# Second wave of a mixture of experts: two experts over all tokens, six over tokens sorted into 13 tiles

**Profile.** The page is one execution under the profiler, slowest core; times in us unless marked ns, Lnnn a source line. Parts: engine busy times, 40 slices in busy tenths (PEclk is TensorE's granted clock), DMA queues, the critical chain, the costliest instruction groups (busy, mean ns, idle before and its releaser), DMA issues.

```text
span 231.9 us, 4790 instructions
## 1 busy us (share of the span) xinstructions
PE 216.2 (93%) x1818; PEld 161.3 (70%) x1818; DVE 134.4 (58%) x441; ACT 108.5 (47%) x234; POOL 30.8 (13%) x57
## 2 busy tenths in 40 slices
PE   0799999999997999999999998999999998999894
PEld 0674666766676576868685676656667776999894
DVE  4888865666969666573852438724555255455311
ACT  4787395453552553427185243344344645003362
POOL 0702000042203312020140000400010112040000
PEclk9999999999999999999999999999999999999999
DMA  6999400000000341000000000000000000020011
GB/s 187 335 408 427 175 3 0 0 3 0 3 0 4 24 27 7 0 0 3 1 0 3 0 0 0 4 0 3 0 3 1 3 0 0 4 90 3 11 34 48
DMA packets 15165, 10.51 MB, mean 45 GB/s; under 512 B 10799, under 2 KB 13983, under 8 KB 14632
## 3 DMA queue, kind: packets, MB, share of 16 engines
q1 hardware_dynamic: 15143, 10.22, 14.1%
HBM read 9.37 MB, written 0.53 MB: 43 GB/s over the span
## 4 chain that ended last, share of the span: by engine, by line
PE 79%; DVE 12%; ACT 2%; DMA 2%; issue 2%; POOL 1%; SPq 0%; ACTq 0%; DVEq 0%
PE ps_s L272 19%; PE ps_a L272 16%; PE ps_o L478 11%; PE ps_o L374 10%; PE ps_t L272 8%; PE ps_t L265 7%; PE ps_o L272 4%; PE ps_t L649 3%; DMA x<-in_x 2%; DVE st L1043 1%; DVE mx L1122 1%; DVE x L1268 1%; DVE lin L1108 1%; ACT lin L865 1%; PE ps_s L278 1%
## 5 line engine op out<-in xcount | busy, mean ns | idle before, releaser
L877 ACT ACTIVATE p<-ps_s 103x768 f32<-103x768 f32 x32 | 25.9, 811 | 33.4 <-PE ps_s L272 33.4
L1122 DVE TENSOR_REDUCE mx<-ps_a 128x8 f32<-128x616 f32 x31 | 24.7, 798 | 20.2 <-PE ps_a L272 19.9
L478 PEld LDWEIGHTS ps_o<-moe,p 128*128 128x128 f32 x256 | 30.6, 192 | 5.3 <-issue 5.1
L478 PE MATMUL ps_o<-moe,p 128*128 128x128 f32 x256 | 31.3, 276 | 0.3 <-DVE x L1268 0.3
L1268 DVE SCALAR_TENSOR_TENSOR x<-ps_o,cw,x 128x128 f32<-128x128 f32 x64 | 18.0, 344 | 19.0 <-PE ps_o L478 18.9
L374 PE MATMUL ps_o<-p,vm 103*36 103x128 f32 x384 | 27.1, 277 | 0.0
L374 PEld LDWEIGHTS ps_o<-p,vm 103*36 103x36 f32 x384 | 18.9, 112 | 7.1 <-issue 6.7
L1022 ACT ACTIVATE q<-ps_o,mb 128x128 f32<-128x128 f32 x32 | 9.1, 368 | 21.5 <-PE ps_o L272 14.9
L896 ACT ACTIVATE p<-ps_s 128x1024 f32<-128x1024 f32 x8 | 8.2, 1025 | 18.7 <-PE ps_s L272 18.7
L724 POOL TENSOR_SCALAR nin<-mv 128x4 f32<-128x4 f32 (+2 forms) x14 | 3.1, 223 | 103.1 <-DVE mv L1046 96.3
L725 POOL TENSOR_TENSOR rstd<-nin,neghalf 128x4 f32<-128x4 f32 (+3 forms) x17 | 15.5, 913 | 1.4
(11 more groups left out here) (180 smaller groups left out, 355.7 us busy)
## 6 DMA issues: line engine op xcount, KB each, us to landing
tw<-in_tw SPq DMA_DIRECT2D x2, 2048.0 KB, 14.7
moe<-in_moe SPq DMA_DIRECT2D x2, 1024.0 KB, 9.0
x<-in_x SPq DMA_DIRECT2D x1, 512.0 KB, 5.3
base<-in_base SPq DMA_DIRECT2D x2, 256.0 KB, 8.1
attn<-mb_row SPq DMA_DIRECT2D x1, 512.0 KB, 3.7
out<-x SPq DMA_DIRECT2D x8, 64.0 KB, 1.5
w<-in_w SPq DMA_DIRECT2D x1, 384.0 KB, 5.8
mw<-in_ctx SPq DMA_DIRECT2D x1, 308.0 KB
```

The lines of the kernel that those rows point to most:

```text
L478: ins = pe.matmul(p[:, k * D:(k + 1) * D], hT[:, n % 2, c, k * TOK:(k + 1) * TOK], moe2[:, n % E0, c, :], start=(c == 0), stop=(c == CK0 - 1))
L877: act.activation(p32[0:CH, n % PRING, :, :], bank(key)[0:CH, :, 0:NC * TOK], ACT.Exp).then_inc(bank_free(key), 1)
L1122: dve.tensor_reduce(mx[:, b % 3, a, :].rearrange("t (r c) -> t r c", r=SIDES)[:, :, 32:32 + HG], bank(key)[:, :, 0:KEYS].rearrange("t r (h ...
```

**Old kernel.**

| what | value |
|---|---|
| median of 3 runs | 233.83 us (233.44 to 234.49) |
| the profiled execution | 233.75 us, span 231.9 us |
| PE (TensorE) busy | 216.2 us, 93% of the span |
| DVE (VectorE) busy | 134.4 us, 58% |
| ACT (ScalarE) busy | 108.5 us, 47% |
| POOL (GpSimd) busy | 30.8 us, 13% |
| chain that ended last | PE 79%, DVE 12%, ACT 2%, DMA 2% |
| granted TensorE clock | 0.998 |

**Computes.**

```python
def L0_ffn(hidden_states, router_w, w1, w2):       # 8 x 128 tokens of 128, E = 8 experts, F = 256
    flat = hidden_states.reshape(-1, H)
    gate_probs = softmax(flat @ router_w)
    topk_w, topk_idx = top_k(gate_probs, 2)        # two experts for each token
    topk_w = topk_w / clip(topk_w.sum(-1), 1e-9)
    cw = zeros((T, E)).at[arange(T)[:, None], topk_idx].add(topk_w)
    h = silu(einsum('td,edf->etf', flat, w1))
    y = einsum('etf,efd->etd', h, w2)
    return einsum('etd,te->td', y, cw)

x = x + tanh(g_xattn[0]) * L0_xattn(layernorm(x), ctx)   # quantised attention, 16 heads
x = x + tanh(g_ffn[0]) * L0_ffn(layernorm(x))
x = x + tanh(g_xattn[1]) * L1_xattn(layernorm(x), ctx)   # plain attention, 16 heads, 77 keys
x = x + tanh(g_ffn[1]) * L1_ffn(layernorm(x))            # feed-forward with weights mixed per sequence
```

**Change tried.** In the second wave only experts 0 and 1 are computed over all 512 tokens (10 expert steps in place of 16). The choices of experts 2 to 7 are sorted. TensorE counts, for every token, how many tokens before it chose each expert; VectorE makes a slot for each choice, each expert beginning a new tile of 128 slots (13 tiles at most); choices of experts 0 and 1 get slots aside. GpSimd scatters the tokens' normalised rows into HBM by eight indirect transfers, SyncE loads each tile's expert number into a register and with it the expert's weights (256 KB for a tile), and then the rows. Each tile is turned, put through its expert and stored; eight indirect gathers bring each token its two results, and VectorE adds them in steps 3 and 6 of the second attention. For that the second wave's routing is done earlier (quantisation ahead of expert 0's sum, router product in expert 3). The first wave's queries and the first three maxima of the second attention stand between the experts and the tiles; the second wave's queries are made in two halves in steps 5 and 9 of that attention. The second attention looks three steps ahead, as the first does. The expert weights lie in one array by expert.

```diff
-EXPERTS = WAVES * E0
+DENSE = 2
+EXPERTS = E0 + DENSE
+TILES = 2 * WB * TOK // 128 + E0 - DENSE - 1
+SLOTS = TILES * 128
...
+TBUF, TGROUPS = 9, [0, 4, 9, TILES]
+TROWS = [0, 2, 7, TILES]
...
-AHEAD_A = [3, 4]
-TURN_M = [1, 2]
+AHEAD_A = 3
+TURN_M = 1
...
+Q1_BACK, Q1_MAKE = [3, 6], [5, 9]
...
+            def count_slots():
+                pe.wait_ge(sem("loaded_sorter"), 16)
+                pe.wait_ge(sem("seen"), 1)
+                p = open_bank(pe, "slots", "t")
+                cols = (WB + 1) * E0
+                rows_seen = seen[:, :, :].rearrange("t b e -> t (b e)")
+                pe.matmul(p[:, 0:cols], sorter[:, 0:128], rows_seen, start=True, stop=False, skip_group_check=True)
+                for b in range(1, WB + 1):
+                    ins = pe.matmul(p[:, b * E0:cols], ones[:, :], rows_seen[:, 0:cols - b * E0], start=False,
+                                    stop=(b == WB), skip_group_check=True)
+                ins.then_inc(bank_full("slots"), 1)
+            def tile_turn(j):
+                if j in TROWS:
+                    pe.wait_ge(sem(f"tile_rows{TROWS.index(j)}"), 16)
+                turn(("txT", j), "t", lambda p: [(p[:, 0:128], tile_x[:, j, :], 128)])
+            def tile_hidden(j):
+                wait_read(pe, ("txT", j))
+                if j in TGROUPS:
+                    g = TGROUPS.index(j)
+                    pe.wait_ge(sem(f"tile_weights{g}"), 16 * (TGROUPS[g + 1] - j))
+                product(("th", j), "sa"[j % 2],
+                        lambda p: [(p[:, c, 0:128], tile_w[j % TBUF][:, c * 128:(c + 1) * 128],
+                                    linT[:, WT + 128 * (j % WB):WT + 128 * (j % WB + 1)]) for c in range(CK0)])
+            def tile_out(j):
+                wait_read(pe, ("th", j))
+                p = open_bank(pe, ("ty", j), "o")
+                for c in range(CK0):
+                    ins = pe.matmul(p[:, 0:D], hT[:, j % 2, c, 0:128],
+                                    tile_w[j % TBUF][:, F0 + c * D:F0 + (c + 1) * D], start=(c == 0),
+                                    stop=(c == CK0 - 1))
+                ins.then_inc(bank_full(("ty", j)), 1)
...
+            def beside_expert(n):
+                if n == 1:
+                    turn_post0(1)
+                if n == 3:
+                    route(1)
+                if n == 4:
+                    count_slots()
             for n in range(EXPERTS):
-                expert_out(n)
-                if n == E0 + 3:
-                    scores_for_max(1, 0)
-                if n == E0 + 5:
-                    scores_for_max(1, 1)
+                expert_out(n, beside_expert)
+                if n == 1:
+                    post0(1)
                 if n + AHEAD < EXPERTS:
                     hidden(n + AHEAD)
                 if n == 2:
-                    turn_post0(1)
-                if n == 3:
-                    post0(1)
-                if n == 5:
                     turn_experts(1)
-                if n == 6:
-                    route(1)
-                if n == E0 + 1:
-                    turn_queries(1, 0)
-                if n == E0 + 2:
-                    queries(1, 0)
-                if n >= EXPERTS - 2:
-                    scores_for_max(1, n - EXPERTS + 4)
-                if n == EXPERTS - 2:
-                    turn_maxima(1, 0)
+            turn_queries(1, 0)
+            idle_products(3)
+            queries(1, 0)
+            idle_products(1)
+            scores_for_max(1, 0)
+            scores_for_max(1, 1, "s")
+            tile_turn(0)
+            tile_turn(1)
+            scores_for_max(1, 2)
+            turn_maxima(1, 0)
+            for j in range(TILES + 1):
+                if 0 < j and j + 1 < TILES:
+                    tile_turn(j + 1)
+                if j < TILES:
+                    tile_hidden(j)
+                if j:
+                    tile_out(j - 1)
             for name in ("gate1", "gate2", "tb"):
                 pe.wait_ge(sem("loaded_" + name), 16)
...
+            def tile_weights(j):
+                g = [k for k in range(3) if TGROUPS[k] <= j][-1]
+                e = sp.value_load(tile_u[0:1, j:j + 1], min_val=0, max_val=E0 - 1)
+                sp.dma_start(tile_w[j % TBUF], io["moe"][bass.ds(e, 1), :, :].rearrange("e p f -> p (e f)")).then_inc(
+                    sem(f"tile_weights{g}"), 16)
+            sp.wait_ge(sem("slots_cleared"), 16)
+            sp.wait_ge(sem("aside_cleared"), 16)
+            sp.wait_ge(sem("tile_experts"), 1)
+            for j in range(TBUF):
+                tile_weights(j)
+            sp.wait_ge(sem("scattered"), 16 * 2 * WB)
+            for g in range(3):
+                j, j1 = TROWS[g], TROWS[g + 1]
+                sp.dma_start(tile_x[:, j:j1, :], slots_in[128 * j:128 * j1, :].rearrange("(j p) d -> p j d", p=128)
+                             ).then_inc(sem(f"tile_rows{g}"), 16)
+            for j in range(TILES):
+                if j + TBUF < TILES:
+                    wait_full(sp, ("ty", j))
+                    tile_weights(j + TBUF)
+                wait_read(sp, ("ty", j))
+                sp.dma_start(slots_out[128 * j:128 * (j + 1), :], tile_y[:, j, :]).then_inc(sem("tiles_stored"), 16)
...
+            inverse_root(("rms0", 1))
             routed(0)
-            for n in range(EXPERTS):
-                if n == 0:
-                    inverse_root(("rms0", 1))
-                if n == 3:
-                    inverse_root(("moe", 1))
-                if n == 6:
-                    routed(1)
-                if n == E0 - 1:
-                    inverse_root(("q1", 0))
-                if n == E0 + 4:
-                    add_bias(0)
-            inverse_root(("q1", 1))
+            inverse_root(("moe", 1))
+            routed(1)
+            pool.wait_ge(sem("slot_rows"), 1)
+            pool.wait_ge(sem("slots_cleared"), 16)
+            for pick in range(2):
+                for k in range(WB):
+                    pool.indirect_dma_start(
+                        slots_in, bass.IndirectOffsetOnAxis(slot_u[:, pick * WB + k:pick * WB + k + 1], 0),
+                        lin[:, 1, k, :], None).then_inc(sem("scattered"), 16)
+            inverse_root(("q1", 0))
+            add_bias(0)
...
+            pool.wait_ge(sem("aside_cleared"), 16)
+            pool.wait_ge(sem("tiles_stored"), 16 * TILES)
+            for half in range(2):
+                for k in range(2 * half, 2 * half + 2):
+                    for pick in range(2):
+                        if half and k % 2 and pick:
+                            inverse_root(("q1h", 0))
+                        pool.indirect_dma_start(
+                            mid[:, pick, k, :], None, slots_out,
+                            bass.IndirectOffsetOnAxis(slot_u[:, pick * WB + k:pick * WB + k + 1], 0)).then_inc(
+                                sem(f"gathered{half}"), 16)
+            inverse_root(("q1h", 1))
...
+            squares_post(1)
+            hidden(0)
+            hidden(1)
...
+            tile_turned(0)
+            tile_turned(1)
+            for j in range(TILES):
+                if 0 < j and j + 1 < TILES:
+                    tile_turned(j + 1)
+                if j >= 2:
+                    wait_full(act, ("ty", j - 2))
+                key = ("th", j)
+                wait_full(act, key)
+                act.activation(hT[:, j % 2, :, 0:128], bank(key)[:, :, 0:128], ACT.Silu).then_inc(bank_free(key), 1)
...
+            def place_slots():
+                wait_full(dve, "slots")
+                p = bank("slots")
+                tiles_of = runs[:, 0, E0:2 * E0]
...
+                counted = p[:, 0:WB * E0].rearrange("t (b e) -> t b e", b=WB)[:, :, DENSE:E0]
+                first = runs[:, 3, E0 + DENSE - 1:2 * E0 - 1].unsqueeze(1).to_broadcast([128, WB, E0 - DENSE])
+                for pick in range(2):
+                    ins = dve.scalar_tensor_tensor(out=place_of[:, pick, :, DENSE:E0], in0=first, scalar=128.0,
+                                                   in1=counted, op0=ALU.mult, op1=ALU.add)
+                ins.then_inc(bank_free("slots"), 1)
+                wait_read(dve, "slots")
+                link(dve.tensor_tensor(chosen[:, :, :, :], oh[:, :, :, :], place_of[:, :, :, :], ALU.mult))
+                link(dve.tensor_reduce(slot_f[:, :].rearrange("t (n b) -> t n b", n=2), chosen[:, :, :, :], AX.X,
+                                       ALU.add))
+                dve.tensor_copy(slot_u[:, :], slot_f[:, :]).then_inc(sem("slot_rows"), 1)
...
+                dve.tensor_copy(tile_u[:, :], tile_f[:, :]).then_inc(sem("tile_experts"), 1)
...
+            def tile_done(j):
+                key = ("ty", j)
+                wait_full(dve, key)
+                dve.tensor_copy(tile_y[:, j, :], bank(key)[:, 0:D]).then_inc(bank_free(key), 1)
+            def add_back(half):
+                dve.wait_ge(sem(f"gathered{half}"), 16 * 4)
+                for pick in range(2):
```

(191 more changed lines are left out.)

23 lines of the change are left out of this document (12 added, 11 removed).

**After the run.** The edit cost 0.93% of the run time.

The changed kernel takes 235.9 us, the kernel before 233.83 us: ratio 1.0093 (95% interval 1.0054 to 1.0133), medians of five executions each. It is slower by 0.9%, where 1% faster was forecast. Four of the five executions of the changed kernel took 235.24 to 236.47 us at a mean granted TensorE clock of 0.998 to 1.0, the fifth 237.29 us at 0.993.

The account below looks back on a forecast made before the run. TensorE was taken to bound the kernel where the change acts. 233.8 - 21.0 + 11.5 + 2.5 + 1.5 + 0.6 + 2.0 = 230.9 us, with unseen waits 231.5 us; range 225 to 241.

Parts of the forecast that it names:

- Six dense experts: Second wave's experts: six experts over 512 tokens go, 3.5 us of TensorE's products each, 21.0 us removed, all on the path.
- queries and first maxima standing alone: Formerly interleaved with experts: TensorE now waits for ScalarE's copies and VectorE's maxima, +2.5 us.
- counting products: Added TensorE products that count the tokens before each token by expert, +0.6 us.
- The tiles: 13 tiles of five 0.11 us passes each; ScalarE paces them at about 0.85 us a tile, 11.5 us with the start.
- Late gathers: Second attention, step 3: rows wanted at about 7.5 us, gathers late by a little, twice; VectorE holds maxima back, +2 us.
- the 1.0 us of GpSimd's smallest power: Lower bound, with a 1.5 us plain 64 KB store, for estimating indirect transfers: 1.3 us to issue, 2 us to land.
- The second attention: VectorE, kept waiting by gathers that come a little late twice, holds the maxima back, +2.0 us.
- routing earlier: Second wave's quantisation ahead of the first expert's sum, slot arithmetic between expert sums: +1.5 us of waits.
- The scatters: GpSimd's eight indirect transfers into HBM, at an estimated 1.3 us to issue each, hide behind experts 4 to 9.

**Why the prediction was wrong.**

The forecast was 231.5 us, 1% faster; the kernel took 235.9 us against 233.83. Six dense experts went as forecast, 21 us of TensorE's time. The main cause of the outcome is that nearly all of it came back in two places: the tiles took 16.4 us (123.89 to 140.26), and the second attention became 4.9 us longer (54.5 to 59.4), of which 4.1 us is the path on which the sorted results return. Without adding back, and without the tiles' stop, the kernel took 229.1 us; with the stop alone gone 233.4 us. From the first expert's output products to the first scores of the second attention the terms are -21.0 removed, +16.4 tiles, +1.7 for queries and first maxima standing alone, +1.0 counting products, -0.7 one maxima product fewer: -2.6 us, where the traces show -2.8 (61.61 to 58.85). Against the forecast's terms the tiles are 4.9 us over and the second attention 2.9; these two turned a gain into a loss. The smaller terms together were 2.6 us under; with all of these the forecast's sum of 230.9 us becomes 236.1.

- **The tiles: the step that failed, 11.5 us against 16.4.** The forecast counted five passes of 0.11 us a tile and concluded that ScalarE sets the pace at 0.85 us, 11.5 us in all. A 128-wide f32 product is two passes here: two hidden products are four records in the trace. A tile is nine passes and TensorE sets the pace, 1.00 us, 13 us in all; the stop before tile 9 adds 2.5 us, and the start and end of the row of tiles 0.9. The rows of before already held the pace: 16 records for the eight output products of an expert (four batches, two halves of the hidden units). Per token TensorE's products cost the same in tiles as before, apart from the turn: 6 x 4 x 128 token rows became 13 x 128, so 46% of the products could go at most, less the turns.
- **The stop before tile 9: not foreseen.** It is 2.5 us, because the last four tiles' weights shared one semaphore and SyncE needs 1.6 us for each load with its register and store. With a semaphore for each of these tiles the kernel took 233.43 us, 2.5 us less. That is still no more than 0.3% below the kernel before (ratio 0.9972, 0.9959 to 0.9986).
- **The clock after the stop: left out of the forecast.** In the changed kernel's own profile it cost nothing. With one more wait removed, that of VectorE's first residual for the other wave's bias, the stop was 2.84 us, and TensorE then ran at 1.2 GHz for 2.8 us, so the kernel took 236.4 us although the attention was 1.2 us shorter. Without adding back, the profiled execution had a stop of 2.96 us, a clock of 0.56 to 0.59 after it, and took 234.3 us; the others took 231.1 to 231.9 us at a clock of 0.999 to 1.0. The Trainium skill, in "TensorE: Matmul & The Clock Gate", section "HAM oscillation — how this bites in real kernels", says that waits for DMA between bursts of products can drop TensorE to half its clock, so that the work behind the wait is slow too. These two traces agree: the four passes of a product pair took 0.85 us after the stop and 0.45 before it.
- **Late gathers: not waited for, by little.** The forecast charged 2 us because the gathers would be late for VectorE, 7.5 us into the second attention. They were later than that: the first four had landed 9.1 us after the first scores (140.26 to about 149.4). But VectorE came to them only after 10.2 us, at 150.43, with no wait in the trace. GpSimd issues an indirect transfer every 1.27 us (1.3 was assumed) and a gather lands after 2.5 us (2 was assumed). That 1.3 was near is partly luck: it leaned on "the 1.0 us of GpSimd's smallest power", and the smallest in the trace of before is 0.55 us. By the fit in the Trainium skill, "DMA: Bandwidth & Descriptors", section "Anatomy of one DMA — SWDGE (gpsimd) path", a transfer of 64 KB takes an estimated 2.15 us; the trace has 2.5 from issue.
- **The second attention: right sign, wrong mechanism, less than half the size.** +2.0 us was forecast, +4.9 came. VectorE holds the maxima back, but by its own work and by what it waits for: adding back, statistics, GpSimd's root and the normalisation stand in its queue in steps 3, 4, 6 and 7, and in steps 5 and 9 the chain of turn, copy, queries, copy, maxima follows. With the results gathered but not added, and the queries made whole and early, the attention took 55.3 us, so this path as a whole costs 4.1 us. Of that, 1.2 is one wait: VectorE's first residual needed GpSimd's bias addition on the second wave as well, which can start only after the returned half is normalised. With that wait split and the stop gone the kernel took 232.1 us, 1.3 less than with the stop alone gone.
- **The shorter look-ahead: left out.** Maxima three steps ahead in place of four cost the kernel before 0.9 us by itself (234.95 against 234.07), and made its second attention 1.5 us longer, 0.6 of it the maxima product that moved there. This doesn't add up with the 4.1 us of the return path: 54.5 + 1.5 + 4.1 is 60.1 us, and the changed kernel shows 59.4. What the look-ahead costs in the changed kernel was not measured.
- **Small terms.** Queries and first maxima alone cost +1.7 us (6.3 us from 117.57 to 123.89, against 4.6 for the same products before); 2.5 was forecast. For routing earlier, 1.5 us of waits was forecast, and nothing is left of it: TensorE waits once among the ten dense experts, 0.33 us, and the kernel before has one such wait of 0.30. The scatters were hidden behind the dense experts, as forecast. Counting cost 1.0 us, 0.6 was forecast.

How the remaining 2.9 us of the return path divide between VectorE's work and the chain of the late queries was not taken apart.

**What to carry to other kernels.**

Count the records of a product in the profile before pricing it: here two passes for each product, in place of one, made TensorE and not ScalarE the engine that paces the tiles. When work is cut out of one stage and its result must come back in a later one, price the return in the queue of the engine that receives it, with everything that stands behind it there. Give each late load its own semaphore, and check what a wait in an in-order queue demands beyond what its reader needs.

**What the hardware showed that was not expected.**

A stop of 2.50 us left the granted clock at 1.00; before the same products, stops of 2.84 and 2.96 us were followed by 2.8 and 3.4 us of work at half of it. The length of the stop alone doesn't explain this: in the stop of 2.84 us the clock had already fallen 2.3 us after TensorE's last product (132.74 to 135.0), and in the stop of 2.96 us only when TensorE began again. What decides stays open. One execution in five of the changed kernel had a lower mean clock as well (0.993) and took 1.4 us more than the median.

Nine loads whose source address comes from a register took SyncE 10.1 us to issue, 1.1 us each, where one such instruction is shown at 0.35 us; where the rest goes was not taken apart.
